# A graph network kernel: score transfers moved into a propagation step, two tile layouts and number formats changed

### What is the reference?

```python
def _L0_gnn_ref(x, edge_index):           # K = 10, ALPHA = 0.1
    norm = deg_inv_sqrt[src] * deg_inv_sqrt[dst]          # self loops added
    def step(xk, _):
        agg = segment_sum(norm[:, None] * xk[src], dst, num_segments=n)
        return (1.0 - ALPHA) * agg + ALPHA * x, None
    return relu(lax.scan(step, x, None, length=K)[0])

def _L1_gnn_ref(node_emb, edge_emb, W_att_w, W_att_b, edge_list):
    seg = concatenate([edge_list[:, 0], edge_list[:, 1]])
    raw = (node_emb @ w_n)[seg] + concatenate([s_edge, s_edge]) + b   # s_edge = edge_emb @ w_e
    score = leaky_relu(raw, 0.2)
    m = segment_max(score, seg)
    ex = exp(score - m[seg])
    att = ex / segment_sum(ex, seg)[seg]
    out = gelu(segment_sum(att[:, None] * concatenate([edge_emb, edge_emb]), seg), approximate=False)
    return where((deg > 0)[:, None], out, node_emb)

x = layernorm(x + _L0_gnn_ref(x, edge_index))
x = layernorm(x + _L1_gnn_ref(x, edge_attr_128, W_att_w, W_att_b, edge_index_t))
```

### Which lines change?

Four things are changed. The 49 transfers that cut the scores are issued one by one in step 7, each after a window's scaling, instead of all in a row before step 7, and the load of the cut segments follows step 7. The tile of masked scores has the tile index innermost, so ScalarE writes it with a stride and VectorE's maximum reads it contiguously. The weighted tiles of VectorE are made from the 32-bit row of numbers 0 to 127 instead of a 16-bit copy of it. The ranks of step 0 are counted from the middle of a window in 16-bit floats, and the window's base is added once, in 32 bits, after the step.

```diff
@@ slots_phase
+            ch.add(eng.tensor_scalar(first[:, :], ps[0][:, W:2 * W], -1.0 - s.WS // 2, float(s.WS), ALU.add, ALU.min))
             for n in range(2):
-                ch.add(eng.tensor_tensor(first[n][:, :], ps[0][:, n * W:(n + 1) * W], winbase[:, :], ALU.add))
                 ch.add(eng.tensor_copy(wins[n][:, :], ps[1][:, n * W:(n + 1) * W]))
@@ of_edges
-    k["first"] = [sb("k_first_d", [P, s.W], FP32), sb("k_first_s", [P, s.W], FP32)]
+    k["first"] = sb("k_first_s", [P, s.W], FP32)
@@ appnp_phase
-        same = sb("same", [EP, s.ET], BF16)
+        same = sb("same", [EP, s.ET], FP16)
         count = sb("count", [EP, s.ET], FP32)
+        rank = count[:, 0:s.ET // 2].bitcast(FP16)
+        ranks = count[:, s.ET // 2:s.ET].bitcast(FP16)
...
-        def steps(eng, body, chunk=None, after_list=None, between=(None, None)):
+        def steps(eng, body, chunk=None, after_list=None, between=(None, None), bodies=None):
-            def one_step(step, par, chunk_at):
+            def one_step(step, par, chunk_at, body=body):
...
-                one_step(LIST_STEPS + 1 + par, par, lambda half, u, size: None)
+                one_step(LIST_STEPS + 1 + par, par, lambda half, u, size: None, bodies[par] if bodies else body)
@@ store_scores
             eng.wait_ge(seg_stored, 16 * 2 * (len(s.PARTS) + 1))
-            with eng.Fori(0, W) as w:
-                begin = eng.value_load(k["begin"][0:1, bass.ds(w, 1)], min_val=0, max_val=s.edges)
-                eng.dma_start(k["window_scores"][bass.ds(w, 1), :, :].squeeze(0),
-                              k["scores"][:, bass.ds(begin, s.WS)]).then_inc(seg_cut, 16)
+
+        def cut_scores(eng, w):
+            begin = eng.value_load(k["begin"][0:1, bass.ds(w, 1)], min_val=0, max_val=s.edges)
+            eng.dma_start(k["window_scores"][bass.ds(w, 1), :, :].squeeze(0),
+                          k["scores"][:, bass.ds(begin, s.WS)]).then_inc(seg_cut, 16)
+
+        def load_scores(eng):
             eng.wait_ge(seg_cut, 16 * W)
             eng.dma_start(staged[0:W, :, 0:s.WS], k["window_scores"]).then_inc(seg_loaded, 16)
@@ slots_of_window
-            ch.link(eng.tensor_tensor_scan(count[:, :], c["ones"][0:EP, 0:1].broadcast_to([EP, s.ET]), same[:, :], k["first"][1][0:EP, bass.ds(h, 1)],
+            ch.link(eng.tensor_tensor_scan(rank[:, :], c["ones"][0:EP, 0:1].broadcast_to([EP, s.ET]), same[:, :], k["first"][0:EP, bass.ds(h, 1)],
                                            ALU.mult, ALU.add))
-            ch.link(eng.tensor_tensor(count[:, :], count[:, :], same[:, :], ALU.mult))
-            ch.add(eng.tensor_tensor(slot, slot, count[:, :], ALU.add))
+            ch.link(eng.tensor_tensor(rank[:, :], rank[:, :], same[:, :], ALU.mult))
+            ch.add(eng.tensor_tensor(ranks[:, :], ranks[:, :], rank[:, :], ALU.add))
@@ finish_slots
             eng.wait_ge(ordered, 1)
+            ch.link(eng.tensor_scalar(slot, k["window"][1][:, :], float(s.WS), float(s.WS // 2), ALU.mult, ALU.add))
+            ch.link(eng.tensor_tensor(slot, slot, ranks[:, :], ALU.add))
             ch.link(eng.tensor_tensor(slot, slot, own[:, :], ALU.subtract))
@@ appnp_phase, ScalarE
-                steps(eng, body, lambda *chunk: keep_rows(eng, *chunk), between=(store_scores, save_maxima))
+                def cut_too(step, par, j, b, visit):
+                    body(step, par, j, b, visit)
+                    cut_scores(eng, j)
+
+                def take_maxima(eng):
+                    load_scores(eng)
+                    save_maxima(eng)
+                steps(eng, body, lambda *chunk: keep_rows(eng, *chunk), None, (store_scores, take_maxima),
+                      (cut_too, body))
@@ appnp_phase, VectorE
-            eng.memset(slot, 0.0).then_inc(slot_dve, 1)
+            eng.memset(ranks[:, :], 0.0).then_inc(slot_dve, 1)
@@ windows_phase
-        scores = sb("w_scores", [P, CAP, P], FP32)
+        scores = sb("w_scores", [P, P, CAP], FP32)
-        rowb = sb("w_row", [P, P], BF16)
...
-                ch.add(eng.tensor_copy(rowb[:, :], c["row"][:, :]))
...
-                    eng.tensor_reduce(highest[:, :], scores[:, :, :].rearrange("p t n -> p n t"), X,
+                    eng.tensor_reduce(highest[:, :], scores[:, :, :], X,
                                       ALU.max).then_inc(reduced, 1)
...
-                        eng.tensor_scalar(weights[:, t, :], rowb[:, :],
+                        eng.tensor_scalar(weights[:, t, :], c["row"][:, :],
                                           place[n][a.ring(len(place[n]))][:, q:q + 1],
                                           weight[a.ring(2)][:, t:t + 1], ALU.is_equal, ALU.mult).then_inc(by_dve, 1)
...
-                        m = eng.activation(scores[:, t, :], hot[a.ring(3)][:, t // 2, :, t % 2], ACT.Copy,
+                        m = eng.activation(scores[:, :, t], hot[a.ring(3)][:, t // 2, :, t % 2], ACT.Copy,
                                            scale=lifted[a.ring(2)][:, t:t + 1])
```

More of the change, by code:

```diff
@@ L1118, in _ @@
                 store_scores(eng)
+                with eng.Fori(0, W) as w:
+                    cut_scores(eng, w)
+                load_scores(eng)
                 save_maxima(eng)
```

### What did one profiled run look like?

The page is one execution under the profiler, slowest core; times in us unless marked ns, Lnnn a source line. Parts: engine busy times, 40 slices in busy tenths (PEclk is TensorE's granted clock), DMA queues, the critical chain, the costliest instruction groups (busy, mean ns, idle before and its releaser), DMA issues. The chain is left out here.

```text
span 4267.4 us, 89111 instructions
## 1 busy us (share of the span) xinstructions
PE 3508.5 (82%) x32107; PEld 3178.1 (74%) x32107; DVE 2467.4 (58%) x5307; ACT 1156.4 (27%) x3255; POOL 1174.4 (28%) x940
## 2 busy tenths in 40 slices
PE   3199988969999999999999993499991577777782
PEld 2188877858888888888888883488881577777772
DVE  8588867994444334433343340123226899999997
ACT  7388870000000000000000000000000565656651
POOL 0300000006666666666676661001200000000000
PEclk9999999989999999999999997799995788989886
DMA  3056565447878877877788873244431665656651
GB/s 103 8 240 252 246 270 202 150 123 237 264 236 255 258 235 243 256 234 251 241 269 254 255 254 101 74 151 149 151 127 32 237 233 213 226 214 225 240 216 37
DMA packets 233763, 849.35 MB, mean 199 GB/s; under 512 B 81855, under 2 KB 104435, under 8 KB 208440
## 3 DMA queue, kind: packets, MB, share of 16 engines
q1 hardware_dynamic: 156228, 727.97, 49.4%
q0 software_dynamic: 69984, 58.40, 5.1%
q10 hardware_dynamic: 7307, 59.78, 4.6%
HBM read 609.63 MB, written 236.42 MB: 198 GB/s over the span
## 5 line engine op out<-in xcount | busy, mean ns | idle before, releaser
L1092 PE MATMUL z_ps<-v_pieces,space 128*128 128x256 f16 x21609 | 2380.4, 274 | 206.2 <-issue 126.1
L1092 PEld LDWEIGHTS z_ps<-v_pieces,space 128*128 128x128 fp8e4 x21609 | 2123.0, 98 | 463.7 <-issue 209.8
L1008 POOL DMA_INDIRECT edge_list_src<-stage,place x850 | 1077.1, 1267 | 854.1 <-issue 818.4
L1136 DVE SCALAR_TENSOR_TENSOR v_z<-z_ps,k_keep,z_part 128x128 f32 (+1 forms) x441 | 154.4, 350 | 1321.5 <-ACT z_part L1113 1316.7
L1113 ACT ACTIVATE z_part<-z_ps,k_keep 128x128 f32<-128x128 f32 x441 | 158.2, 367 | 2434.6 <-PE z_ps L1092 1810.8
L732 ACT ACTIVATE a_matrix<-a_ps 128x784 fp8e4<-128x784 f32 x392 | 322.5, 824 | 66.5 <-PE a_ps L692 40.4
L703 PE MATMUL a_psz<-v_pieces,a_matrix 128*128 128x256 f16 x2401 | 324.1, 272 | 9.1 <-issue 7.5
L1867 PE MATMUL w_ps_sum<-w_rows_d,w_weights 128*128 128x129 f32 x1862 | 291.9, 325 | 0.0
L1867 PE MATMUL w_ps_sum<-w_rows_s,w_weights 128*128 128x129 f32 x1862 | 273.1, 304 | 22.1 <-ACT w_weights L1806 21.7
L1798 ACT ACTIVATE w_scores<-w_hot,w_lifted 128x128 f32<-128x128 bf16 x931 | 277.6, 393 | 16.3 <-DVE w_highest L1703 9.7
L1867 PEld LDWEIGHTS w_ps_sum<-w_rows_d,w_weights 128*128 128x128 f32 x1862 | 278.8, 238 | 0.0
(11 more groups left out here) (291 smaller groups left out, 2208.7 us busy)
## 6 DMA issues: line engine op xcount, KB each, us to landing
space<-adjacency SPq DMA_DIRECT2D x441, 784.0 KB, 9.7
edge_list_src<-zeros SPq DMA_DIRECT2D x49, 1263.5 KB, 6.0
w_rows_s<-edge_list_src SPq DMA_DIRECT2D x49, 1263.5 KB, 7.2
w_rows_d<-edge_list_dst SPq DMA_DIRECT2D x49, 1263.5 KB, 9.4
edge_list_dst<-stage ACTq DMA_DIRECT2D x36, 1163.8 KB
stage<-in_edge_attr_dram SPq DMA_DIRECT2D x36, 1120.0 KB
adjacency<-a_matrix SPq DMA_DIRECT2D x49, 784.0 KB
w_turned_s<-places_src SPq DMA_DIRECT2D x49, 640.0 KB, 5.2
```

The lines of the kernel that those rows point to most:

```text
L1008: eng.indirect_dma_start(k["list"][1], bass.IndirectOffsetOnAxis(ap=place[b][:, e:e + 1], axis=0), stage[b][:, e, :], None).then_inc(scatt ...
L1092: m = eng.matmul(out, matrix[b][:, w, :], pieces[par][:, w, :], start=w == 0, stop=w == W - 1)
```

### How fast was the old version?

| | |
|---|---|
| time before (median of 3) | 4276.49 us (4275.16 to 4277.57) |
| the profiled execution's own time | 4269.24 us |
| its span | 4267.4 us |
| TensorE matmuls busy | 3508.5 us (82%) |
| VectorE busy | 2467.4 us (58%) |
| ScalarE busy | 1156.4 us (27%) |
| GpSimd busy | 1174.4 us (28%) |
| mean granted TensorE clock | 0.926 |

### What was predicted before the run?

Each stretch has its own limit: VectorE in step 0, ScalarE's issue queue between steps 6 and 7, mainly VectorE in the attention. The sum was 4276 - 33 - 112 - 128 = 4003 us, range 3945 to 4070.

### What happened to the run time?

Faster: a run takes 5.1% less time than it did.

The kernel takes 4059.5 us after the change (median of 4, 4057.05 to 4060.31), against 4275.82 us before (median of 4): a ratio of 0.9493, with a 95% interval of 0.9476 to 0.9509. That is 216 us less, where 273 were forecast.

What follows compares the result with a forecast made beforehand.

Steps and rivals of the forecast that it cites:

- The transfers: Between steps 6 and 7: 49 transfers issued one per window hide behind matmuls, ending TensorE's 117 us standstill; 112 us gained.
- a new block after step 7: After step 7: the load blocks ScalarE and VectorE perhaps 25 to 30 us, accumulators cover 37; 5 us given back.
- The 16-bit ranks: Step 0: multiply and add fall from 1.05 to 0.60 us each, more than the 0.74 us lag; about 33 us go.
- The contiguous maximum: Attention: VectorE's maximum falls from 4.32 us strided to 2.82 contiguous, counted as 1.6 us less per window.
- the rival of the prediction: Attention: ScalarE's scattered score writes run three times slower, limiting at 25 us a window, about 4460 us; chance of slower 0.04.
- The 32-bit row: Attention: VectorE's 23 weighted tiles per window, 0.26 us apiece, cost 0.06 us less each, 1.4 us together.
- 2.6 of 3.0 us kept per window: Attention: VectorE's period falls from 18.2 to 15.2 us; with interlocking TensorE waits, 2.6 us count, 128 us in all.

### Why the forecast held, and which term was wrong

The kernel became 5.1% faster, 4059.5 us after 4275.8, where 4003 had been forecast in a range of 3945 to 4070. The measured time lies 10.5 us inside the slow end of that range. The direction and the three places were right, and each gain but one came out within 8 us of its forecast; that one term of the sum, about 60 us, was wrong by its full size.

**The transfers, the main cause: forecast 112 us, measured about 119.** TensorE stood still for 117 us because ScalarE issued 49 transfers in a row, one every 2.5 us, and meanwhile scaled no window. Issued one per window of step 7 they cost no time that shows: that step is one run of matmuls without a gap. With the transfers and the load behind them alone put back in a row, the stall was 119 us and the kernel took 4173 us. ScalarE's first scaling in step 7, in the trace of before and then of after:

```profile
2721.34 1.91 ACT L1113 ACTIVATE z_part<-z_ps,k_keep 128x128 f32<-128x128 f32 x7 [157.24 <-issue]
```

```profile
2567.28 0.37 ACT L1122 ACTIVATE z_part<-z_ps,k_keep 128x128 f32<-128x128 f32 x1 [31.82 <-POOLq L1021]
```

Before, its pause was 157 us, of which the matmuls of seven accumulators (39.3 us there) covered the start; the rest, some 118 us, is the stall. The pause of 32 us that is left, in which it issues the stores of the scores and waits, is covered whole.

The forecast had taken off 5 us for a new block after step 7, where ScalarE and VectorE now wait for the load of the segments. The block is there, and free. ScalarE's timeline of the kernel after:

```profile
2801.84 1.08 ACTq L905 DMA_DIRECT2D window_scores<-edge_scores  x1
2806.01 0.91 ACTq L911 DMA_DIRECT2D stage<-window_scores  x1
...
2826.04 1.14 ACT L1122 ACTIVATE z_part<-z_ps,k_keep 128x128 f32<-128x128 f32 x4 [24.69 <-DVE stage L922]
```

ScalarE is away for 24.7 us, but seven accumulators take 37.6 us or more of matmuls, so TensorE runs through step 8 without a gap.

**The 16-bit ranks: forecast 33 us, measured 34.** VectorE lagged by 0.74 us in each of the 49 windows of step 0; multiply and add fell from 1.05 to 0.60 us each, 0.9 us together, which is more than the lag. The forecast had taken the 0.60 us from a copy of as many 32-bit elements, another operation in another format; that it fitted (603 against 604 ns) was in part luck. TensorE's wait at the end of step 0 fell from 35.9 to 2.06 us, and with the old ranks put back it was 35.9 us again. A further saving in those operations should gain nothing, though no run tried it: the matmuls of step 0 now take 264.1 us without a gap, as long as those of step 7 (263.9).

**The contiguous maximum: forecast 1.6 us for a window, measured 1.64.** It fell from 4.32 to 2.68 us, as the contiguous maximum elsewhere in the trace had suggested. Strides between 4-byte elements, 512 bytes apart, were its whole surplus. (The Trainium skill, "SBUF — State Buffer", Door 1: The DMA port swizzle, says that accesses which each fall in another 16-byte line pay a penalty; VectorE's reading agrees, at 1.78 against 1.10 ns an element, while ScalarE, which now writes with steps of 76 bytes, is busy 306 instead of 298 ns a tile.) ScalarE waits some 5 us per window for VectorE's scores anyway, so its strided writes are hidden, and the rival of the prediction, by which they would run three times slower and make ScalarE the limit, did not come about.

**The 32-bit row: forecast about 60 us, measured none. This is the step that failed.** Of the 3.0 us that were to go from each window, 1.4 were to come from VectorE's 23 weighted tiles: each, 0.26 us at its rate, was to take 0.06 us less with both sides 32 bits wide. For the 0.06 us the prediction named no row, and no run shows it. A weighted tile takes 346 ns with either row, and 0.261 us by its rate with either; with the 16-bit row put back the attention took 778.6 instead of 777.2 us. The tile's time lies elsewhere: halving its columns saved 34 ns, so 128 columns are some 68 of the 346 ns, at 1.9 elements a nanosecond; a constant in place of one of the two scalars read from SBUF saved 66 ns, and 0.06 us by the rate (186.6/931 is 0.200); the rest, some 210 ns, no run took apart. (The Trainium skill, "VectorE: DVE Perf Modes", What auto-detection actually checks, grants two elements a cycle when a single source and the destination are in SBUF and their outermost dimensions are both even or equal, and asks for 16-bit types only in the other modes. The trace agrees that the type of the source does not matter here: 346 ns with either.) The trace of before had a hint of this. Two instructions of the same kind on one single element, the first with two scalars from SBUF, the second with one and no second arithmetic step, between 3400 and 4200 us:

```profile
L1719 DVE TENSOR_SCALAR w_best<-w_best,k_lift,v_best_dst 128x1 f32<-128x1 f32 x44 | 12.0, 273 | 4.9
...
L1721 DVE TENSOR_SCALAR w_best<-w_best,v_score 128x1 f32<-128x1 f32 x44 | 9.4, 214 | 4.7
```

One element costs 273 ns and 128 cost 346, so the other 127 add 73 ns; at twice their rate that is an estimated 37 ns less, and not 60.

**What VectorE gained and did not keep: forecast 2.6 of 3.0 us kept per window, measured 1.31 of 1.64.** (The window's period was misread as 18.2 us, from 44 windows in 800 us, though the attention ends before these 800 us do; 840.0 us over 48 windows are 17.5. The sum goes by differences, so nothing hung on it.) Of 79 us of shorter maxima, 62.8 us reached the end. VectorE's idle time in the attention grew by 14.8 us, and 12 of these are its wait for TensorE's transposition of the maximum, from 4.2 to 16.5 us. The transposition is queued behind six weight tiles, and with the maximum 1.64 us shorter these are, in 12 windows, no longer done when it is ready; 7.2 of the 16.5 us fall on two windows in which ScalarE also began its tiles 3 us late. With the transposition queued ahead of them the wait disappeared, the attention took 762.2 instead of 777.2 us, and the kernel 4042 us. VectorE's idle time fell by 13.7 us with it, to 45.1, about what it was before the change; with the old layout the same move took only 2.5 us off it. So most of the loss was an order that had fitted the longer maximum.

Taken apart in the traces: 33.9 us in step 0, 119.6 in step 7, 62.8 in the attention, 4.4 us lost in steps 1 to 6 and 0.3 gained in the rest make the span's 212.2 us. The three putting-backs, by their ratios, are 119, 68 and 35 us, 222 together against 217 for the whole change, which their intervals (some 6 us each) allow. What the 4.4 us in steps 1 to 6 are stays open; other runs with the same code there differ by as much (1611.6 to 1617.7 us).

### What carries over to other kernels?

Before pricing a faster number format, look for the same operation at a much smaller size in the trace: if one element costs nearly as much as 128 (here 273 against 346 ns), the format can save little, and the number of scalars read from SBUF may matter more. A queue of issues on an engine that others wait for can be spread over a loop whose period is longer than one issue, and a block is free as long as the buffers behind it last longer than it does. When an operation on the limiting engine gets shorter, go through the queues of the engines that answer it: what was put ahead of the answer to fill the old wait may now be in its way.

### What did the runs show of the hardware that was not expected?

A VectorE operation of one source with two scalars from SBUF has some 280 ns that do not depend on its columns (346 ns at 128 columns, less 68 for the columns; 273 ns at one element), and 66 of them go with the second scalar (346 against 280 ns at 128 columns). ScalarE's writes in steps of 76 bytes hardly lower its rate (busy 306 against 298 ns a tile) while the time of a single one grows from 393 to 522 ns. The maximum over 2,432 elements takes 4.32 us at strides of 512 bytes and 2.68 us contiguous, on the same engine and with the same result.
